# Layer 2's products of the plain sums as three 16-bit matmuls instead of one in fp32, with their copies moved

## The chip, the core and the metric

One Trainium2 core runs the kernel. The metric is device time in microseconds (us); of a kernel that is timed, the median of several runs stands. The profile is one more execution, recorded by the hardware profiler. Engines: TensorE (PE; its weight loads are PEld), VectorE (DVE), ScalarE (ACT), GpSimd (POOL) and SyncE (SP).

## What is computed

Four graph layers on one node matrix x (3327 x 256) and one 0/1 matrix adj (3327 x 3327). Layer 2 of the four is the one that is changed:

```python
# layer 2 (x is the normalized output of layer 1; adj_a = adj_b = adj)
type_sum_a = adj_a @ x
type_sum_b = adj_b @ x
attn_a = sigmoid(concat([type_sum_a, x], 1) @ Wa.T + ba)
attn_b = sigmoid(concat([type_sum_b, x], 1) @ Wb.T + bb)
h = x @ W_sa
scores = (h @ a_left)[:, None] + (h @ a_right)[None, :]
e = where(adj_a != 0, exp(-leaky_relu(scores, 0.01)), 0)
x_a = (e / (sum(e, 1) + 1e-5)) @ h
x_b = adj_b @ (x @ W_gcnb) + b_gcnb
return sigmoid(attn_a * x_a + attn_b * x_b)
# x = layernorm(x + layer2(x)), and so for each of the four layers
```

Layer 4 divides by the row sums of adj, which come out of layer 2's products too; layer 3 needs the column counts ("degrees").

## The kernel before

The nodes are 26 blocks of 128 (NB), padded to 3328. The whole of adj lies turned in SBUF as 8-bit numbers (adj_t), and x as a pair of 16-bit parts, high and low (xs). The code counts layers from 0, so that layer1 there is layer 2 here.

Layer 2 goes over the destination nodes in 7 chunks (CH): six of 512 and one of 256, the narrow one. Each chunk has 13 steps (Q), each over two source blocks; they are numbered from 0, so the second step is step 1. For a chunk TensorE makes two sums: the plain sums adj @ x in PSUM pair PZ (plain_step, L892, 8 matmuls a step) and the weighted sums in pair PA (weighted_step, L909, 12 matmuls a step). In the first chunk plain and weighted steps alternate; later the plain steps run three ahead, so that a chunk ends with three weighted steps, and the next begins with three plain ones, which overwrite PZ.

The weights of a step come out of a small pipeline: exponentials (ScalarE, L471), two steps ahead; mask (VectorE, L1370), one ahead; high, the 16-bit copy (ScalarE, L539); low, its remainder (VectorE, L1388). A step may run up to four ahead of TensorE. In the first chunk ScalarE and VectorE also split x for the plain sums (x_high, middle_block; x_low), and from step 6 on ScalarE has a degree sum in most steps (degrees, L588), which reads half a row block of adj_t and writes a copy that nobody reads into the tile spill.

When a chunk's plain sums are done, ScalarE copies them to zt (take_z, L617), in the second chunk's third step and in the second step of the later ones; the weighted sums go to ut (take_ut, L624) in the fourth step. The next chunk's first plain step waits for the one, its first weighted step for the other. Then come the products with the weights (attention_products, L875): for each unit of two blocks and each block, zt against wg (W_gcnb, Wa, Wb and a column that gives the row sums: 259 columns) and ut against wsa (257 columns), both in fp32. A unit's products fill the four banks of quad, so they wait until VectorE has mixed the unit before (unit_mix, L1435). Between lie unit_columns (L1405), tanh_gates, unit_coefs and weigh_plain. There are 13 units; units 10, 11 and 12 end in or behind the narrow chunk, unit 12 behind the first step of layer 3.

Layers 1 and 3 already make such products from 16-bit parts (L828, L967): ScalarE writes a high part scaled by ZS, VectorE the remainder, and the weights lie as three 16-bit parts, scaled by a power of two that a maximum over all partitions gives (weight_scale, L1132; the maximum over partitions is a partition_all_reduce on GpSimd, L402 and L447).

Each engine runs its own instruction stream in the order in which it is written; semaphores are all that couples them.

## Time and profile before

| | |
|---|---|
| median of 3 runs | 898.8 us (898.46 to 899.26) |
| the profiled execution | 898.43 us, its span 896.4 us |
| TensorE busy | 859.8 us (96%) |
| VectorE / ScalarE / GpSimd busy | 586.1 / 465.1 / 124.5 us |
| granted TensorE clock, mean | 0.997 |

The span runs from the first to the last instruction; 2.0 us lie around it. A busy share is a mean over all stages, and matmuls are pipelined, so how much a change saves is read from the stage that it is in: whether TensorE waits there, and for whom. An operation of a group carries the line of the kernel and, as out<-in, the tiles' names; zone is one large tile that holds the weights of the pipeline, t1 and others. PE rows of the chain are exclusive times; those of the timeline include the time until the last result is out, so neighbours overlap.

### The profile page before, as it was taken

To read this page: it belongs to the slowest core of one execution; us is meant where nothing else is said; L and a number is where in the kernel's file an instruction comes from. 1 tells how busy PE (TensorE), PEld (TensorE's weight loads), DVE (VectorE), ACT (ScalarE), POOL (GpSimd) and SP (SyncE) were. 2 spreads that over 40 slices of the span, in tenths; PEclk is the share of its full clock that TensorE was granted. 3 is DMA by queue.
4 is the path that set the end of the run, shared out by engine and by line. 5 is a ranking of instruction groups with operands and counts; after the bars stand their busy time and mean duration, and the time that the engine had idled before them with its cause. 6 is when DMAs were issued, how large, how long until landed. Compare 5 with 4: busy or idle time off the path is not lost. (4 is left out here: it accounts for less than half of the span.)

```text
span 896.4 us, 13949 instructions
## 1 busy us (share of the span) xinstructions
PE 859.8 (96%) x5260; PEld 534.5 (60%) x5260; DVE 586.1 (65%) x1566; ACT 465.1 (52%) x631; POOL 124.5 (14%) x275
## 2 busy tenths in 40 slices
PE   1989999999999999999999999999999999999996
PEld 1878888985445455545545554587455555575565
DVE  5677878779884766766776787676534334465434
ACT  2657556656896958958777788653100000000122
POOL 1001101102000130232122012121200000010222
PEclk9999999999999999999999999999999999999998
DMA  9999676411010010100100000000000000000111
GB/s 318 306 275 425 267 261 249 115 14 30 13 13 1 1 13 1 13 1 0 13 1 1 7 1 0 4 2 1 0 1 1 1 1 1 1 2 1 34 56 65
DMA packets 23693, 56.13 MB, mean 63 GB/s; under 512 B 8269, under 2 KB 17099, under 8 KB 21067
## 3 DMA queue, kind: packets, MB, share of 16 engines
q1 hardware_dynamic: 23626, 55.24, 19.1%
q8 instruction: 41, 0.67, 0.3%
q14 instruction: 26, 0.21, 0.1%
HBM read 51.81 MB, written 3.42 MB: 62 GB/s over the span
## 5 line engine op out<-in xcount | busy, mean ns | idle before, releaser
L921 PE MATMUL sum<-zone,xs 128*128 128x512 f16 (+1 forms) x1092 | 232.0, 364 | 0.5 <-DVE zt L1165 0.5
L814 PE MATMUL sum<-adj_t,xs 128*128 128x256 fp8e4 (+1 forms) x1688 | 228.0, 292 | 0.7 <-DVE adj_t L1226 0.7
L814 PEld LDWEIGHTS sum<-adj_t,xs 128*128 128x128 f16 x1688 | 164.4, 98 | 48.6 <-issue 1.0
L921 PEld LDWEIGHTS sum<-zone,xs 128*128 128x128 f16 x1092 | 106.8, 98 | 113.0 <-DVE zt L1165 1.0
L1392 DVE TENSOR_TENSOR zone<-zone 128x1024 f16<-128x1024 f32 (+1 forms) x91 | 104.3, 1146 | 96.7 <-ACT zone L545 96.7
L904 PE MATMUL sum<-adj_t,xs 128*128 128x512 fp8e4 (+1 forms) x728 | 158.9, 364 | 0.0
L545 ACT ACTIVATE zone<-zone 128x1024 f16<-128x1024 f32 (+1 forms) x91 | 90.1, 990 | 92.6 <-PE sum L921 83.9
L1382 DVE SCALAR_TENSOR_TENSOR zone<-zone,columns,adj_t 128x512 f32<-128x512 f32 (+1 forms) x182 | 120.8, 705 | 0.8 <-issue 0.7
L904 PEld LDWEIGHTS sum<-adj_t,xs 128*128 128x128 f16 x728 | 71.2, 98 | 73.9 <-ACT zt L622 0.2
L481 ACT ACTIVATE zone<-slb,columns 128x512 f32<-128x512 f32 (+1 forms) x182 | 114.5, 677 | 0.3
L386 POOL TENSOR_TENSOR little<-little 128x2 f32<-128x2 f32 x52 | 15.9, 306 | 615.9 <-DVE little L1238 364.6
L814 PE MATMUL sum<-adj_t,zone 128*128 128x512 fp8e4 (+1 forms) x392 | 82.6, 364 | 0.0
L595 ACT ACTIVATE spill<-adj_t 128x1664 bf16<-128x1664 fp8e4 x52 | 81.8, 1573 | 0.0
L1049 PE MATMUL sum<-adj_t,zone 128*128 128x512 fp8e4 (+1 forms) x416 | 75.9, 339 | 0.0
L725 ACT ACTIVATE slb<-quad 128x512 f32<-128x512 f32 x13 | 7.8, 597 | 129.9 <-PE quad L977 129.9
L814 PEld LDWEIGHTS sum<-adj_t,zone 128*128 128x128 f16 x392 | 38.4, 98 | 37.3
L1049 PEld LDWEIGHTS sum<-adj_t,zone 128*128 128x128 f16 x416 | 40.7, 98 | 31.7
L511 ACT ACTIVATE adj_t<-zone 128x3328 uint8<-128x3328 f32 x18 | 53.5, 2970 | 1.6 <-DMA zone<-in_adj_dram 1.6
L388 POOL TENSOR_TENSOR little<-little,mhalf 128x2 f32<-128x2 f32 x52 | 40.4, 777 | 4.1
L1235 DVE BATCH_NORM_STATS2 little<-x 128x6 f32<-128x256 f32 x104 | 38.6, 413 | 0.0
L745 ACT ACTIVATE x<-x,little 128x256 f32<-128x256 f32 x26 | 14.2, 593 | 41.3 <-POOL little L398 41.3
L1671 DVE SCALAR_TENSOR_TENSOR x<-quad,columns,x 128x256 f32<-128x256 f32 x26 | 11.8, 483 | 34.4 <-PE quad L995 34.4
(190 smaller groups left out, 859.2 us busy)
## 6 DMA issues: line engine op xcount, KB each, us to landing
zone<-in_adj_dram SPq DMA_DIRECT2D x19, 1663.5 KB, 8.2
adj_t<-in_adj_dram SPq DMA_DIRECT2D x4, 1600.0 KB, 8.7
out_dram<-x SPq DMA_DIRECT2D x6, 512.0 KB, 2.9
x<-in_x_dram SPq DMA_DIRECT2D x2, 1280.0 KB, 7.8
zone<-in_adj_dram SPq DMA_DIRECT2D x2, 832.0 KB, 8.6
zone<-in_adj_dram SPq DMA_DIRECT2D x2, 831.5 KB, 11.9
slb<-sl_rows SPq DMA_DIRECT2D x6, 256.0 KB, 4.7
zone<-in_adj_dram SPq DMA_DIRECT2D x1, 1455.6 KB, 8.1
```

Source lines behind the costliest of these rows:

```text
L388: g.tensor_tensor(out=rstd[:, 2 * place:2 * place + 2], in0=ve[:, :], in1=mhalf[:, 0:2], op=ALU.pow).then_inc(signal, 1)
L481: ins = a.activation(wf[:, g % WFS, mi, 0:width], slb[:, c % 2, 0:width], ACT.Exp, scale=-0.99, bias=wbias[:, 2 * q + mi:2 * q + mi + 1])
L511: a.activation(bytes_row[k % 2], raw[:, slot, :].rearrange("p (c n) -> p c n", c=Q), ACT.Copy).then_inc(cast_done, 1)
L545: a.activation(wr[:, g % WRS, 0, :, 0:width], wf[:, g % WFS, :, 0:width], ACT.Copy).then_inc(w_high, 1)
L595: a.activation(spill[:, :], adj_t[:, m, part * (NP // 2):(part + 1) * (NP // 2)], ACT.Copy, scale=1.0 / EDGE, accum_out=degp[:, part * NB ...
L814: ins = mm(bank[:, f, 0:width], parts[:, 2 * q + mi, part, f * P:(f + 1) * P], adj_t[:, 2 * q + mi, start:start + width], start=(is_first ...
L904: ins = mm(PZ[:, f, 0:width], xs[:, 2 * q + mi, part, f * P:(f + 1) * P], adj_t[:, 2 * q + mi, c * WIDE:c * WIDE + width], start=(q == 0 a ...
L921: ins = mm(PA[:, f, 0:width], xs[:, 2 * q + mi, part, f * P:(f + 1) * P], wr[:, g % WRS, wpart, mi, 0:width], start=(q == 0 and mi == 0 an ...
L1049: ins = mm(pairs[u % 2][:, at // WIDE, 0:w], us[:, 2 * q + mi, part, :], adj_t[:, 2 * q + mi, start + at:start + at + w], start=(first(q) ...
L1235: v.bn_stats(st[:, b, :], x32[:, n + b, :]).then_inc(st_done, 1)
L1382: ins = v.scalar_tensor_tensor(out=wf[:, g % WFS, mi, 0:width], in0=wf[:, g % WFS, mi, 0:width], scalar=wcap[:, 2 * q + mi:2 * q + mi + 1] ...
L1392: v.tensor_tensor(wr[:, g % WRS, 1, :, 0:width], wf[:, g % WFS, :, 0:width], wr[:, g % WRS, 0, :, 0:width], ALU.subtract).then_inc(w_low, 1)
```

## The change

Six edits belong together.

1. The weights wg are scaled by a power of two and split into three 16-bit parts (w1_parts, in the tile spill), in steps 1, 5 and 6 of the first chunk: maximum (VectorE, GpSimd), a chain of column instructions (VectorE), high part (ScalarE), remainder and a scaled copy (VectorE).
2. take_z writes the high part at scale ZS, and take_low1 on VectorE the remainder. TensorE waits for z_low instead of zt_ready.
3. take_z stands in the second step of every chunk, take_ut in the third. Right behind the loop, take_z and take_low1 come first.
4. The product with wg is three 16-bit matmuls for each half of the inner dimension.
5. The degree sums write their unread copy, as 8-bit numbers, over wg, since spill is taken; the first of them waits for w1_rest.
6. The scale is taken out where quad is read; the row sums take a second instruction. The load of b1row into spill waits for the last products.

```diff
 GpSimd
             shifted_deviation(HALVES - 1, 0, cshift[:, :])
+            pool.wait_ge(s1_made, 1)
+            g.partition_all_reduce(s1col[:, 1:2], s1col[:, 0:1], P, bass.bass_isa.ReduceOp.max).then_inc(s_pool, 1)
 SyncE
-            sp.wait_ge(deg_part, 2 * NB)
+            sp.wait_ge(prod_done, 2 * NB)
             sp.dma_start(b1row, b31.partition_broadcast(P)).then_inc(b1_loaded, 16)
 ScalarE
                 if k == 0:
+                    act.wait_ge(w1_rest, 2)
                     act.wait_ge(adj_padded, 1)
...
-                a.activation(spill[:, :], adj_t[:, m, part * (NP // 2):(part + 1) * (NP // 2)],
-                             ACT.Copy, scale=1.0 / EDGE, accum_out=degp[:, part * NB + m:part * NB + m + 1]).then_inc(deg_part, 1)
+                a.activation(wg_bytes, adj_t[:, m, part * (NP // 2):(part + 1) * (NP // 2)],
+                             ACT.Copy, scale=1.0 / EDGE, saturate=False, accum_out=degp[:, part * NB + m:part * NB + m + 1]).then_inc(deg_part, 1)
...
-                a.activation(zt[:, :, 0:width], PZ[:, :, 0:width], ACT.Copy).then_inc(zt_ready, 1)
+                a.activation(z16[:, 0, :, 0:width], PZ[:, :, 0:width], ACT.Copy, scale=ZS).then_inc(zt_ready, 1)
...
+                        if q == 5:
+                            act.wait_ge(s1_made, 7)
+                            a.activation(w1_parts[:, 0, :, 0:D + 2], wg[:, :, 0:D + 2], ACT.Copy,
+                                         scale=s1col[:, 3:4]).then_inc(w1_high, 1)
...
-                    if c > 0 and q == (2 if c == 1 else 1):
+                    if c > 0 and q == 1:
                         take_z(c - 1)
-                    if c > 0 and q == 3:
+                    if c > 0 and q == 2:
                         take_ut(c - 1)
...
             layer1()
+            take_z(CH - 1)
             unit_parts(STEPS)
-            take_z(CH - 1)
 TensorE (attention_products; plain_step and layer 3's first chunk change their wait in the same way)
-                pe.wait_ge(zt_ready, ZT1 + c + 1)
+                pe.wait_ge(z_low, c + 1)
...
-                        mm(quad[:, 2 * b, 0:D + 3], zt[:, k, at:at + P], wg[:, k, :], start=(k == 0), stop=(k == 1))
+                        for i, (part, wpart) in enumerate(((0, 0), (0, 1), (1, 2))):
+                            mm(quad[:, 2 * b, 0:D + 3], z16[:, part, k, at:at + P], w1_parts[:, wpart, k, :],
+                               start=(k == 0 and i == 0), stop=(k == 1 and i == 2))
 VectorE
+            def gate_weights(n):
+                if n == 1:
+                    v.tensor_reduce(s1col[:, 0:1], wg[:, :, 0:D + 2], AX.XY, ALU.max, apply_absolute_value=True).then_inc(s1_made, 1)
+                    v.memset(w1_parts[:, 0, :, D + 2:D + 3], 0.5).then_inc(w1_rest, 1)
+                    v.memset(w1_parts[:, 1, :, D + 2:D + 3], 0.0)
+                if n == 5:
+                    weight_scale(s1col, s1_made, 2, XS * ZS)
+                if n == 6:
+                    dve.wait_ge(w1_high, 1)
+                    v.scalar_tensor_tensor(out=w1_parts[:, 1, :, 0:D + 2], in0=wg[:, :, 0:D + 2], scalar=s1col[:, 3:4],
+                                           in1=w1_parts[:, 0, :, 0:D + 2], op0=ALU.mult, op1=ALU.subtract).then_inc(w1_rest, 1)
+                    dve.wait_ge(w1_rest, 1)
+                    v.tensor_scalar(w1_parts[:, 2, :, :], w1_parts[:, 0, :, :], ZS, None, ALU.mult).then_inc(w1_rest, 1)
+
+            def take_low1(c):
+
+                width = widths(c)
+                dve.wait_ge(zt_ready, ZT1 + c + 1)
+                v.scalar_tensor_tensor(out=z16[:, 1, :, 0:width], in0=z16[:, 0, :, 0:width], scalar=-1.0 / ZS,
+                                       in1=PZ[:, :, 0:width], op0=ALU.mult, op1=ALU.add).then_inc(z_low, 1)
...
                 v.tensor_scalar(rowsum[:, 2 * unit:2 * unit + 2], quad[:, 0::2, D + 2:D + 3].rearrange("p b o -> p (b o)"),
-                                MAGIC, MAGIC, ALU.add, ALU.subtract).then_inc(rows_summed, 1)
+                                2.0 / (D * XS * SHIFT * ZS), MAGIC, ALU.mult, ALU.add).then_inc(rows_summed, 1)
...
+                dve.wait_ge(rows_summed, 2 * unit + 1)
+                v.tensor_scalar(rowsum[:, 2 * unit:2 * unit + 2], rowsum[:, 2 * unit:2 * unit + 2], MAGIC, None,
+                                ALU.subtract).then_inc(rows_summed, 1)
...
+                if 0 < c < CH and q == 1:
+                    take_low1(c - 1)
...
+            take_low1(CH - 1)
             unit_parts(STEPS + 1)
```

(s1_made counts one for the maximum and one for each link of the scale, so the wait for 7 is for the sixth link. weight_scale has two links more for this layer.)

Where instructions move, the order of each engine shows it. Line numbers of the changed kernel are higher by 3 to 45: its L550, L486, L473, L601, L628 and L635 are high, exponentials, x_high, degrees, take_z and take_ut. First ScalarE, in steps 5 and 6 of the first chunk, before:

```order
L468 ACTIVATE xs<-x 128x2x256
L545 ACTIVATE zone<-zone 128x1024 [waits step_done,masked]
L481 ACTIVATE zone<-slb,columns 128x512 [waits w_low]
L481 ACTIVATE zone<-slb,columns 128x512
L468 ACTIVATE xs<-x 128x2x256
L595 ACTIVATE spill,degp<-adj_t 128x1664 [waits unpacked,adj_padded]
```

And after:

```order
L473 ACTIVATE xs<-x 128x2x256
L682 ACTIVATE spill<-wg,little 128x2x258 [waits s1_made]
L550 ACTIVATE zone<-zone 128x1024 [waits step_done,masked]
L486 ACTIVATE zone<-slb,columns 128x512 [waits w_low]
L486 ACTIVATE zone<-slb,columns 128x512
L473 ACTIVATE xs<-x 128x2x256
L601 ACTIVATE wg,degp<-adj_t 128x1664 [waits unpacked,adj_padded,w1_rest]
```

The high part of the weights stands ahead of step 6's high copy, and the first degree sum has one more semaphore to wait for. ScalarE at the start of the second chunk, before:

```order
L545 ACTIVATE zone<-zone 128x1024 [waits step_done,masked]
L481 ACTIVATE zone<-slb,columns 128x512 [waits w_low]
L481 ACTIVATE zone<-slb,columns 128x512
L622 ACTIVATE zt<-sum 128x1024 [waits prod_done,z_done]
L545 ACTIVATE zone<-zone 128x1024 [waits step_done,masked]
L481 ACTIVATE zone<-slb,columns 128x512 [waits w_low]
L481 ACTIVATE zone<-slb,columns 128x512
L629 ACTIVATE ut<-sum 128x1024 [waits prod_done,step_done]
```

The high copy ahead of L622 is the third step's there. After, L628 follows the second step's:

```order
L550 ACTIVATE zone<-zone 128x1024 [waits step_done,masked]
L486 ACTIVATE zone<-slb,columns 128x512 [waits w_low]
L486 ACTIVATE zone<-slb,columns 128x512
L628 ACTIVATE zt<-sum 128x1024 [waits prod_done,z_done]
L550 ACTIVATE zone<-zone 128x1024 [waits step_done,masked]
L486 ACTIVATE zone<-slb,columns 128x512 [waits w_low]
L486 ACTIVATE zone<-slb,columns 128x512
L635 ACTIVATE ut<-sum 128x1024 [waits prod_done,step_done]
```

Both copies moved up by one high copy and two exponentials. Last, VectorE right behind the loop, where unit 11's columns (L1410 to L1423) begin, before:

```order
L1392 TENSOR_TENSOR zone<-zone 128x2x256 [waits w_high]
L1410 TENSOR_TENSOR little<-little 128x4 [waits xab_dots,cols_act]
L1414 SCALAR_TENSOR_TENSOR little<-quad,little 128x4 [waits prod_done,cols_made]
L1416 TENSOR_TENSOR little<-quad,columns 128x2
L1419 TENSOR_TENSOR zone<-quad,biasg 128x256 x2
L1420 TENSOR_SCALAR columns<-quad 128x2
L1423 RECIPROCAL little<-little 128x2 [waits cols_made]
```

And after:

```order
L1428 TENSOR_TENSOR zone<-zone 128x2x256 [waits w_high]
L1182 SCALAR_TENSOR_TENSOR zt<-zt,sum 128x2x256 [waits zt_ready]
L1446 TENSOR_TENSOR little<-little 128x4 [waits xab_dots,cols_act]
L1450 SCALAR_TENSOR_TENSOR little<-quad,little 128x4 [waits prod_done,cols_made]
L1452 TENSOR_TENSOR little<-quad,columns 128x2
L1455 TENSOR_TENSOR zone<-quad,biasg 128x256 x2
L1456 TENSOR_SCALAR columns<-quad 128x2
L1459 RECIPROCAL little<-little 128x2 [waits cols_made]
L1461 TENSOR_SCALAR columns<-columns 128x2 [waits rows_summed]
```

The remainder (L1182), which waits for ScalarE's copy, stands ahead of the columns, and a second instruction of the row sums behind them.

## Rows read from the trace of the kernel before

**Rows 1.** Stage table: us, then busy time (instructions) of each engine, TensorE clock, DMA
```profile
228.40:264.70 36.30, 36.30 (x170) 16.36 (x168) 30.74 (x41) 35.99 (x50) 0.00 (x0) 1.00 0.10 14
```

**Rows 2.** Chain that ended last: start us, us, engine, tile, line, count
```profile
622.20 0.88 PE quad L887 x4
...
654.16 1.32 PE quad L967 x12
```

**Rows 3.** Timeline, first chunk: start us, us, engine, line, operation, count [idle, releaser]
```profile
228.49 1.06 ACT L545 ACTIVATE zone<-zone 128x1024 f16<-128x1024 f32 x1 [2.35 <-DVE zone L1382]
...
229.50 0.68 DVE L1190 SCALAR_TENSOR_TENSOR xs<-x,xs 128x512 f16<-128x512 f32 x1
229.62 1.33 ACT L481 ACTIVATE zone<-slb,columns 128x512 f32<-128x512 f32 x2
...
230.86 0.62 ACT L468 ACTIVATE xs<-x 128x512 f16<-128x512 f32 x1
231.38 1.57 ACT L595 ACTIVATE spill<-adj_t 128x1664 bf16<-128x1664 fp8e4 x1
```

**Rows 4.** Groups by line and form: count | busy us, mean ns | idle before
```profile
L1172 DVE SCALAR_TENSOR_TENSOR zt<-zt,sum 128x1024 f16<-128x1024 f16 x6 | 7.3, 1221 | 21.6 <-ACT zt L464 21.6
...
L1571 DVE SCALAR_TENSOR_TENSOR zone<-w,little,zone 128x512 f16<-128x512 f32 x1 | 0.8, 754 | 0.0
...
L713 ACT ACTIVATE zone<-w,little 128x512 f16<-128x512 f32 x1 | 0.7, 727 | 6.1 <-DVE little L1145 6.1
...
L1562 DVE TENSOR_REDUCE little<-w 128x1 f32<-128x512 f32 x1 | 0.7, 685 | 0.0
...
L1172 DVE SCALAR_TENSOR_TENSOR zt<-zt,sum 128x512 f16<-128x512 f16 x1 | 0.7, 681 | 0.0
```

**Rows 5.** Timeline, VectorE: first and last link of a weight scale in layer 1
```profile
33.84 0.14 DVE L1142 TENSOR_SCALAR little<-little 128x1 f32<-128x1 f32 x1
...
34.79 0.15 DVE L1147 TENSOR_SCALAR little<-little 128x1 f32<-128x1 f32 x1
```

**Rows 6.** Timeline, first chunk to second
```profile
261.26 1.06 ACT L545 ACTIVATE zone<-zone 128x1024 f16<-128x1024 f32 x1
...
263.63 1.00 ACT L622 ACTIVATE zt<-sum 128x1024 f32<-128x1024 f32 x1
...
264.77 5.34 PE L904 MATMUL sum<-adj_t,xs 128*128 128x512 fp8e4 x24
```

**Rows 7.** Timeline, second chunk to third
```profile
325.13 1.00 ACT L622 ACTIVATE zt<-sum 128x1024 f32<-128x1024 f32 x1
...
327.87 5.34 PE L904 MATMUL sum<-adj_t,xs 128*128 128x512 fp8e4 x24
```

**Rows 8.** Timeline, end of layer 2
```profile
612.45 0.16 DVE L1414 SCALAR_TENSOR_TENSOR little<-quad,little 128x4 f32<-128x4 f32 x1 [3.32 <-PE quad L889]
...
613.05 4.09 PE L921 MATMUL sum<-zone,xs 128*128 128x256 f16 x36
...
613.25 0.60 ACT L622 ACTIVATE zt<-sum 128x512 f32<-128x512 f32 x1 [4.33 <-PE sum L904]
...
620.21 1.11 PE L887 MATMUL quad<-wg,zt 128*128 128x259 f32 x4 [1.35 <-DVE zone L1441]
```

**Rows 9.** Timeline, GpSimd: last step ahead of the new reduction, and an old reduction
```profile
221.31 0.52 POOL L398 TENSOR_TENSOR little<-little 128x2 f32<-128x2 f32 x1
...
639.75 0.38 POOL L445 PARTITION_ALL_REDUCE little<-little  x1 [5.86 <-issue]
```

**Rows 10.** Timeline, TensorE at the start and the end of the kernel
```profile
20.29 1.92 PE L814 MATMUL sum<-adj_t,xs 128*128 128x256 fp8e4 x8
...
24.26 1.04 PE L814 MATMUL sum<-adj_t,xs 128*128 128x256 fp8e4 x8
...
888.07 1.13 PE L995 MATMUL quad<-w,zt 128*128 128x256 f32 x4 [0.47 <-ACT zt L737]
```

**Rows 11.** Stage table behind the last matmul; 0.50 is the granted clock
```profile
891.00:892.00 1.00, 0.00 (x0) 0.00 (x0) 0.00 (x0) 0.00 (x0) 0.84 (x3) 0.50 0.46 158
```

More of the change, by code:

```diff
@@ L129, in piece @@
             return ap if len(shape) == 1 else ap.rearrange("p (a b) -> p a b", a=shape[0])
-        s0col, s2col = piece(6), piece(6)
+        s0col, s1col, s2col = piece(6), piece(8), piece(6)
         vcol, kcol, mxc, mxp, bab, scu = piece(4), piece(4), piece(4), piece(3), piece(2), piece(7)
@@ L172, in four_graph_layers @@
         w0_parts = [tile.bitcast(F16).rearrange("p (k d) -> p k d", k=2) for tile in (biasg[:, :], t[:, 1, :], w02[:, 0, 0:D])]
+        w1_parts = spill[:, 0:6 * (D + 3)].bitcast(F16).rearrange("p (j k d) -> p j k d", j=3, k=2)
+        wg_bytes = wg[:, :, :].rearrange("p k d -> p (k d)").bitcast(F8)[:, 0:NP // 2]
         w2_parts = zone[:, 2 * NB * P:2 * NB * P + 6 * (D + 1)].bitcast(F16).rearrange("p (j k d) -> p j k d", j=3, k=2)
@@ L193, in four_graph_layers @@
         zlo_ready, s0_made, s2_made, s_pool = sem("zlo_ready"), sem("s0_made"), sem("s2_made"), sem("s_pool")
+        s1_made, w1_high, w1_rest, z_low, rows_scaled = sem("s1_made"), sem("w1_high"), sem("w1_rest"), sem("z_low"), sem("rows_scaled")
         w0_high, w0_rest, w2_high, w2_rest = sem("w0_high"), sem("w0_rest"), sem("w2_high"), sem("w2_rest")
@@ L427, in degree_roots @@
                 two = slice(2 * p, 2 * p + 2)
-                pool.wait_ge(rows_summed, p + 1)
+                pool.wait_ge(rows_summed, 2 * p + 2)
                 column(g.tensor_scalar(r3[:, two], rowsum[:, two], 1.0, None, ALU.add))
@@ L882, in attention_products @@
                     pe.wait_ge(y_done, NB)
-                    pe.wait_ge(w1_centered, 4)
+                    pe.wait_ge(w1_rest, 3)
                 for b in range(2):
@@ L899, in plain_step @@
                 if q == 0 and c > 0:
-                    pe.wait_ge(zt_ready, ZT1 + c)
+                    pe.wait_ge(z_low, c)
                 for mi in range(2):
@@ L998, in layer2 @@
                 if first(c):
-                    pe.wait_ge(zt_ready, ZT2)
+                    pe.wait_ge(z_low, CH)
                     spots = {0: lambda: attention_products(HALVES - 1), 4: weight_sums}
@@ L1147, in weight_scale @@
                 link(v.tensor_scalar(col[:, 5:6], col[:, 2:3], 2.0 ** -14 / factor, None, ALU.mult))
+                if signal is s1_made:
+                    link(v.tensor_scalar(col[:, 6:7], col[:, 3:4], ZS, None, ALU.mult))
+                    link(v.tensor_scalar(col[:, 7:8], col[:, 5:6], 0.5, None, ALU.mult))
+            def gate_weights(n):
[16 more added lines that the diff above has]
+                                       in1=PZ[:, :, 0:width], op0=ALU.mult, op1=ALU.add).then_inc(z_low, 1)
             def first_weights_max():
@@ L1366, in center_gates @@
                 dve.wait_ge(w2_loaded, 64)
-                v.tensor_scalar(biasg[:, :], biasg[:, :], XS, None, ALU.mult).then_inc(prep_read, 1)
+                v.tensor_scalar(biasg[:, :], biasg[:, :], s1col[:, 4:5], None, ALU.mult).then_inc(prep_read, 1)
                 dve.wait_ge(prep_read, 1)
@@ L1413, in unit_columns @@
                 dve.wait_ge(prod_done, NB + 2 * unit + 2)
-                v.scalar_tensor_tensor(out=gate[:, two, :], in0=quad[:, 0::2, D:D + 2], scalar=1.0 / XS, in1=xab[:, two, :],
+                v.scalar_tensor_tensor(out=gate[:, two, :], in0=quad[:, 0::2, D:D + 2], scalar=s1col[:, 5:6], in1=xab[:, two, :],
                                        op0=ALU.mult, op1=ALU.add).then_inc(gate_pre, 1)
@@ L1428, in unit_coefs @@
                 dve.wait_ge(gate_tanh, unit + 1)
-                v.tensor_scalar(coef[:, two, :], gate[:, two, :], 1.0, 0.5 / XS, ALU.add, ALU.mult).then_inc(q_read, 1)
+                v.tensor_scalar(coef[:, two, :], gate[:, two, :], 1.0, s1col[:, 7:8], ALU.add, ALU.mult).then_inc(q_read, 1)
                 dve.wait_ge(biased, 2 * unit + 2)
@@ L1432, in unit_coefs @@
                 dve.wait_ge(cols_made, 4 + 3 * unit + 3)
-                v.tensor_tensor(coef[:, two, 0], coef[:, two, 0], den[:, two], ALU.mult).then_inc(coef_done, 1)
+                v.scalar_tensor_tensor(out=coef[:, two, 0], in0=coef[:, two, 0], scalar=s1col[:, 6:7], in1=den[:, two],
+                                       op0=ALU.mult, op1=ALU.mult).then_inc(coef_done, 1)
             def unit_mix(unit):
@@ L1521, in _ @@
                     first_chunk(n)
+                    gate_weights(n)
                 if n == Q - 1:
@@ L1564, in _ @@
             v.memset(w2_parts[:, 1, :, D:D + 1], 0.0)
-            weight_scale(s2col, s2_made, 2, XS * ZS)
+            weight_scale(s2col, s2_made, 3, XS * ZS)
             v.tensor_scalar(degb[:, :], degb[:, :], s2col[:, 5:6], None, ALU.mult).then_inc(cols_dve, 1)
```

## The prediction

> **What bounds the kernel now.** I read the stage table first, then the chain of waits, then the timeline at the places that the change touches. In layer 2 of the network TensorE runs nearly without a gap: in 228.4 to 264.7 it is busy 36.30 of 36.30 us, and ScalarE 35.99 of 36.30 [rows 1]. So a microsecond less on TensorE is a microsecond off the time, as long as what feeds it stays early; and the reader is to see that in the first chunk ScalarE has no slack at all. The groups by line give the prices of single instructions, and the timeline gives what each step was late or early by.
>
> **What the change removes.** Per block, the product of the plain sums is two fp32 matmuls, recorded as 4 passes: 0.88 us [rows 2]. After, it is six 16-bit matmuls. Layer 3 of the network does the same with 257 columns, 12 of them for two blocks in 1.32 us [rows 2], so 0.66 us a block and 0.67 with 259 columns. 26 blocks x 0.21 = **5.5 us less on TensorE**, all in a stretch where it is the bound.
>
> **What it adds in the first chunk.** The weights have to be scaled and split first. VectorE, in step 1, gets an absolute maximum over 512 elements (0.69 us [rows 4]) and two tiny memsets, 0.8 us together. It had no gap from there to step 5, so step 5's x_low, which ended at 229.50 + 0.68 = 230.18 [rows 3], ends at 231.0. Behind it comes the chain of eight dependent column instructions; five such spacings take 34.79 - 33.84 = 0.95 us [rows 5], so 0.19 each; ScalarE's wait is for the sixth, at 231.0 + 1.15 = 232.2. Is GpSimd's maximum there by then? Its preceding instruction ended at 221.31 + 0.52 = 221.8 [rows 9], 0.8 later now; the reduction at the end of the layer stood 5.86 us idle first [rows 9], a switch of its program, so it is ready near 228.8: hidden by 2.2 us, and one for one on what follows if it takes longer.
>
> ScalarE in step 5 waits for this, makes the high part (0.73 us [rows 4], to 232.9) and only then does step 6's high copy, which stood at 228.49 [rows 3]. Then exponentials and x_high (1.33 and 0.62 us less overlap [rows 3]) end at about 235.65. The first degree sum, at 231.38 [rows 3], writes into the tile of the weights and so waits for the remainder: VectorE's step 6 does x_low (0.68, behind x_high), then the remainder (0.75 [rows 4]), ending at 237.1. ScalarE's degree sum starts at **237.15 instead of 231.38: 5.8 us late**. Two of ScalarE's waits meet the one stretch where it has nothing to give.
>
> From there ScalarE works without idle time to the copy of the plain sums at 263.63 [rows 1, 6]. The copy moves one step up, ahead of a high copy and two exponentials (263.63 - 261.26 = 2.37 us [rows 6]): start 263.63 + 5.8 - 2.4 = 267.0, end 268.0. The new remainder on VectorE takes 1.22 us [rows 4] and a hand-over 0.1 on each side: TensorE gets the next chunk's first plain step at 269.5, where before it started at 264.77, right behind its last weighted step [rows 6]. **+4.8 us**. Lateness of less than 1 us in steps 7 and 9 lies inside this, not beside it. Bounds: if VectorE and ScalarE had the lead that later chunks have, 0; if the switch on GpSimd takes 3 us more, 5.6.
>
> **The other chunk starts.** There ScalarE is paced by TensorE, so the order of events is the same each time: copy 325.13 to 326.13, next plain step at 327.87 [rows 7]. The copy was 1.74 us early; 0.1 + 1.22 + 0.15 of it is now used by the remainder, and 0.27 us is left. I take **0** for these four and for the narrow one. Without that cover each 0.1 us costs 0.5 us in all. VectorE's columns of the second unit go 2.2 us later there; it stood idle for more than that behind them, as the following high copies wait for TensorE.
>
> **The end of the layer.** TensorE's products of the last unit wait for VectorE's mix of the unit before, which already costs 1.35 us of idle TensorE at 620.21 [rows 8]. The chain to this mix started with the gate columns at 612.45, 0.6 us before TensorE's last plain step ended at 613.05 [rows 8]. Now VectorE's stream has take_low1 ahead of the columns, and this waits for ScalarE's copy (613.25 to 613.85 [rows 8]): it runs from 613.95 for 0.68 us [rows 4], the first column instruction and a hand-over take 0.2, and the gate columns start at 614.8 on the same scale. 2.3 us later, plus 0.1 for the second instruction of the row sums: **+2.4 us** on an already waiting TensorE. Bounds: 0 (if the chain is not what it waits for) and 2.6. The moved tanh of ScalarE is done before VectorE asks for it.
>
> **Small parts.** The second row-sum instruction is 0.1 us in 13 units and matters once more, in the narrow chunk, where VectorE runs full into the products of unit 11: +0.1. The degree sums cost the same with 8-bit output by their element count. SP's load of b1row moves from before to behind the last products; what reads it comes only behind the degree columns and the weights of layer 3, so no one waits. x_low, exponentials and layers 3 and 4 are unchanged.
>
> **Sum.** -5.5 + 4.8 + 2.4 + 0.1 = +1.8 us against the profiled execution, 898.4 + 1.8 = 900.2. That execution is 0.4 under the median of the runs shown, so I forecast **900.6 us**. By 0.2%, about what a measurement can tell here, this is just at the edge of slower.
>
> **Rivals.**
> The clock of TensorE falls in a pause (slower). TensorE would stand about 4 us at the first chunk's end and about 3.7 at 620. In this profile its pauses inside the run are short (1.35 us [rows 8]) and cost no clock. But after its last matmul, which ended at 889.20, the granted clock is 0.50, that is 1.2 GHz, in 891 to 892 [rows 10, 11]. What the lower level costs shows at the start: eight matmuls took 1.92 us at 20.29 and 1.04 at 24.26 [rows 10]. The 3.97 us between these two starts hold two such groups with their transposes, which take about 1.1 us each at the full clock: 1.8 us lost. One fall gives 902.4, both 904.2. It decides if a pause reaches the length that lets the clock drop, which lies somewhere between 1.35 and 4 us or above.
> The Trainium skill, "TensorE: Matmul & The Clock Gate", section "Why this matters for your kernels", says the same in general: pauses between bursts of matmuls, once long enough, put the array back to half clock. If its rule bites at both pauses the sum is +5.4 instead of +1.8; no row of this case has a pause of this length in mid-run.
>
> The first chunk has more lead than I read (faster). If ScalarE's lateness is made good before the boundary, that stall is 0 and the time 898.8 - 5.5 + 2.4 + 0.1 = 895.8. Against it: ScalarE's 35.99 of 36.30 us [rows 1].
>
> Only the end stall is missing: 898.8 - 5.5 + 4.8 + 0.1 = 898.2. For it: the change puts the copy early; against it: the idle 1.35 us already there.
>
> The cover at the four wide boundaries is too thin, or the GpSimd switch late: 0.3 us x 4, or up to 0.8, so 901.4 to 902.6. That the change doesn't do what it says would be the fp32 passes remaining, which the instruction order excludes.
>
> **Chances.** Forecast 0.42, its own range 899.2 to 902.0; a fall of the clock 0.24; thin cover or late switch 0.12; end stall missing 0.09; lead in the first chunk 0.13. Faster than 897.0: 0.14. Slower than 900.6: half of the forecast's 0.42 plus 0.24 and 0.12, taken as 0.56. Within: 0.30. The range takes in the missing end stall and one fall of the clock with a little more: 897.6 to 903.8.
>
> **What would show it.** TensorE's products of the plain sums at 0.11 us a matmul, 26 x 0.67 us. ScalarE's wait for VectorE of 3 to 4 us in step 5 and of 1.5 us ahead of the first degree sum; TensorE idle for about 4 us ahead of the second chunk's first plain step, and 3.7 us ahead of the last unit's products; no wait at the other chunk starts. The granted clock at 1.00 behind both pauses says the first rival is wrong. If the first pause is under 2 us, my reading of ScalarE's saturation is wrong and the kernel is faster.

## The result: 903.6 us, and the profile after

| kernel | median us (lowest to highest) | runs | granted clock, profiled run |
|---|---|---|---|
| before | 898.84 (898.14 to 899.26) | 6 | 0.997 |
| after | 903.58 (902.26 to 904.88) | 6 | 0.992 |

The changed kernel is slower: the ratio is 1.0057, with a 95% interval of 1.0047 to 1.0067, or 4.7 us where 1.8 were forecast. The profiled execution took 903.46 us (span 901.6), against 898.43 before. The place where ScalarE was to have no slack comes first, in the timeline of the kernel after, first chunk of layer 2 (start us, us, engine, line; in brackets the idle time before it and what ended it). In this execution everything up to layer 2 was 0.78 us earlier than in [rows 3].

```profile
227.76 0.78 POOL L420 PARTITION_ALL_REDUCE little<-little  x1 [6.08 <-issue]
...
229.96 0.14 DVE L1154 TENSOR_SCALAR little<-little 128x1 f32<-128x1 f32 x1
...
231.09 0.73 ACT L682 ACTIVATE spill<-wg,little 128x516 f16<-128x516 f32 x1 [5.10 <-DVE little L1159]
...
233.89 0.61 ACT L473 ACTIVATE xs<-x 128x512 f16<-128x512 f32 x1
235.93 1.59 ACT L601 ACTIVATE wg<-adj_t 128x1664 fp8e4<-128x1664 fp8e4 x1 [1.43 <-DVE spill L1173]
```

GpSimd's maximum is there at 228.54, ahead of the first of the eight links at 229.96, so the 6.08 us for which it stood idle first, with nothing that the profile shows it waiting for, are hidden. ScalarE waits 5.10 us for the scale, where the same engine had waited 2.35 us for something else before [rows 3], and 1.43 us for the remainder of the weights. The first degree sum starts at 235.93, or 236.7 on the scale of before, instead of 231.38. Then TensorE, at the start of the second chunk, with its weighted steps (L933) and plain steps (L916):

```profile
261.76 2.75 PE L933 MATMUL sum<-zone,xs 128*128 128x512 f16 x12
268.18 8.03 PE L916 MATMUL sum<-adj_t,xs 128*128 128x512 fp8e4 x24 [3.67 <-DVE zt L1182]
276.04 2.75 PE L933 MATMUL sum<-zone,xs 128*128 128x512 f16 x12
```

And the stage table of the kernel after over the same place (stretch, then busy us and instructions of PE, PEld, DVE, ACT and POOL, the granted clock, DMA share, GB/s):

```profile
264.00:266.00 2.00, 0.51 (x3) 0.02 (x1) 2.00 (x4) 2.00 (x4) 0.00 (x0) 1.00 0.58 116
266.00:268.00 2.00, 0.00 (x0) 0.00 (x0) 2.00 (x2) 2.00 (x3) 0.00 (x0) 0.70 0.00 0
268.00:270.00 2.00, 1.82 (x5) 0.73 (x6) 2.00 (x4) 2.00 (x4) 0.00 (x0) 0.50 0.00 0
270.00:272.00 2.00, 2.00 (x7) 0.63 (x6) 2.00 (x4) 2.00 (x3) 0.00 (x0) 0.50 0.00 0
272.00:274.00 2.00, 2.00 (x7) 0.80 (x6) 2.00 (x3) 0.05 (x1) 0.00 (x0) 0.59 0.00 0
274.00:276.00 2.00, 2.00 (x11) 0.88 (x9) 0.37 (x1) 0.00 (x0) 0.00 (x0) 1.00 0.00 0
```

Two things are to be seen. TensorE stands still for 3.67 us. And when it goes on, it does so at a granted clock of 0.50, which is 1.2 of its 2.4 GHz, until about 273.6: the same 24 matmuls take 8.03 us that took 5.34 [rows 6]. The pause moved this place by 268.18 - 264.77 + 0.78 = 4.2 us and the clock by another 2.7.

At the other chunk starts nothing waits: the page's groups of the kernel after give the plain steps 3.7 us of idle time in all, and that is this one pause.

```profile
L916 PE MATMUL sum<-adj_t,xs 128*128 128x512 fp8e4 (+1 forms) x728 | 161.6, 368 | 3.7 <-DVE zt L1182 3.7
```

The end of layer 2, in the timeline of VectorE, then of TensorE, of the kernel after:

```profile
615.42 0.69 DVE L1182 SCALAR_TENSOR_TENSOR zt<-zt,sum 128x512 f16<-128x512 f16 x1 [4.32 <-ACT zt L628]
...
616.21 0.22 DVE L1450 SCALAR_TENSOR_TENSOR little<-quad,little 128x4 f32<-128x4 f32 x1
```

```profile
612.18 0.83 PE L898 MATMUL quad<-spill,zt 128*128 128x259 f16 x6
612.85 1.03 PE L901 MATMUL quad<-wsa,ut 128*128 128x257 f32 x4
...
614.59 4.09 PE L933 MATMUL sum<-zone,xs 128*128 128x256 f16 x36
618.52 1.89 PE L824 MATMUL sum<-adj_t,zone 128*128 128x512 fp8e4 x8
624.30 0.83 PE L898 MATMUL quad<-spill,zt 128*128 128x259 f16 x6 [3.90 <-DVE zone L1481]
...
629.05 5.13 PE L824 MATMUL sum<-adj_t,zone 128*128 128x512 fp8e4 x23
```

The six matmuls of a block take 612.85 - 612.18 = 0.67 us, in place of the 0.88 of [rows 2]. The pause ahead of the last unit's products is 3.90 us, from 1.35 [rows 8]. From there the four groups of products run to 629.05, 4.75 us. Where the clock stays at 1.00, as in experiment 2 below, they take 3.08 us, so 1.67 us are lost. The granted clock in the three windows shows why:

```profile
624.00:626.00 2.00, 1.70 (x9) 1.47 (x10) 2.00 (x5) 2.00 (x5) 0.00 (x0) 0.80 0.00 0
626.00:628.00 2.00, 2.00 (x9) 1.37 (x8) 0.63 (x2) 0.10 (x1) 0.00 (x0) 0.50 0.00 0
628.00:630.00 2.00, 2.00 (x9) 1.20 (x9) 0.67 (x4) 0.21 (x1) 0.00 (x0) 0.85 0.00 0
```

The sum against before, at the place where layer 3 goes on behind these products, which is this row of the timeline of the kernel before:

```profile
623.78 4.48 PE L814 MATMUL sum<-adj_t,zone 128*128 128x512 fp8e4 x20
```

629.05 - 623.78 = 5.3 us late. Behind the second chunk's first plain step it was 6.1 (276.04 against 264.77 + 5.18 = 269.95), of which 2.7 clock. In the next 20 blocks 4.1 us were gained (the narrow chunk's first plain step came at 582.22, before at 580.25). The last six blocks gave 1.5 more (the four groups of a unit take 3.07 us in place of 3.56). The pauses ahead of units 10 and 11 took 0.6 of it back: 1.14 us in place of 0.86, as the row below shows, and 0.30 us (at 610.64) where there was none. Then 2.55 of pause and 1.67 of clock were added.

```profile
591.82 0.83 PE L898 MATMUL quad<-spill,zt 128*128 128x259 f16 x6 [1.14 <-DVE zone L1481]
```

### The profile page after: what moved, and what is told of

Read it like the earlier page. It is cut to its first block and busy times, and to the rows that moved or that the text cites. A ratio compares the mean times of both kernels' runs of the same rounds, so it can differ in the third digit from the quotient of the medians.

```text
span 901.6 us, 14093 instructions
## 1 busy us (share of the span) xinstructions
PE 859.2 (95%) x5312; PEld 529.6 (59%) x5312; DVE 601.1 (67%) x1599; ACT 466.3 (52%) x632; POOL 125.1 (14%) x276
## 5 line engine op out<-in xcount | busy, mean ns | idle before, releaser
L933 PE MATMUL sum<-zone,xs 128*128 128x512 f16 (+1 forms) x1092 | 232.0, 364 | 0.6 <-DVE zt L1201 0.5
L933 PEld LDWEIGHTS sum<-zone,xs 128*128 128x128 f16 x1092 | 106.6, 98 | 113.5 <-DVE zone L1428 1.3
L916 PE MATMUL sum<-adj_t,xs 128*128 128x512 fp8e4 (+1 forms) x728 | 161.6, 368 | 3.7 <-DVE zt L1182 3.7
L550 ACT ACTIVATE zone<-zone 128x1024 f16<-128x1024 f32 (+1 forms) x91 | 90.1, 991 | 86.2 <-PE sum L933 75.9
L916 PEld LDWEIGHTS sum<-adj_t,xs 128*128 128x128 f16 x728 | 71.8, 99 | 79.9 <-DVE zt L1182 4.2
L486 ACT ACTIVATE zone<-slb,columns 128x512 f32<-128x512 f32 (+1 forms) x182 | 114.6, 677 | 0.6
L601 ACT ACTIVATE wg<-adj_t 128x1664 fp8e4<-128x1664 fp8e4 x52 | 81.9, 1574 | 1.4 <-DVE spill L1173 1.4
```

The source lines that it names most:

```text
L486: ins = a.activation(wf[:, g % WFS, mi, 0:width], slb[:, c % 2, 0:width], ACT.Exp, scale=-0.99, bias=wbias[:, 2 * q + mi:2 * q + mi + 1])
L550: a.activation(wr[:, g % WRS, 0, :, 0:width], wf[:, g % WFS, :, 0:width], ACT.Copy).then_inc(w_high, 1)
L601: a.activation(wg_bytes, adj_t[:, m, part * (NP // 2):(part + 1) * (NP // 2)], ACT.Copy, scale=1.0 / EDGE, saturate=False, accum_out=degp[ ...
L916: ins = mm(PZ[:, f, 0:width], xs[:, 2 * q + mi, part, f * P:(f + 1) * P], adj_t[:, 2 * q + mi, c * WIDE:c * WIDE + width], start=(q == 0 a ...
L933: ins = mm(PA[:, f, 0:width], xs[:, 2 * q + mi, part, f * P:(f + 1) * P], wr[:, g % WRS, wpart, mi, 0:width], start=(q == 0 and mi == 0 an ...
```

## The experiments

The theory: the products became cheaper as forecast; two pauses took that back, one of them because ScalarE waits in a stretch without slack; and half clock behind both pauses made the remaining 3 to 4 us. The rivals: the pauses alone did it and the clock cost nothing on the path; the fall of the clock belongs to the new products and not to the pauses; ScalarE's added work, not its waits, makes the first pause. Every kernel was timed beside the kernel before on the same chip, which took 898.84 us beside experiments 1, 3, 5 and 6, 898.65 beside 4, 7 and the version with all three edits of 9, and 898.36 beside 2, 8 and the version without edit 5. A comparison between kernels of different groups carries these differences of up to 0.5 us. The edits are to the changed kernel unless said.

**1. Filling the first pause.** Products of no use keep TensorE at work while it waits:

```diff
                 if q == 0 and c > 0:
+                    if c == 1:
+                        for _ in range(14):
+                            mm(quad[:, 0, 0:WIDE], xs[:, 0, 0, 0:P], adj_t[:, 0, 0:WIDE], start=True, stop=True)
                     pe.wait_ge(z_low, c)
```

> The changed kernel with 14 extra matmuls of 512 columns (about 3.0 us of TensorE work, into a free bank, read by nobody) ahead of TensorE's wait for the plain sums at the start of the second chunk. They lie inside the pause of 3.7 us. Theory A (the granted clock falls because TensorE stands still, and TensorE then runs at half clock while it is the bound): the clock stays at 1.00 there, the 24 plain matmuls behind the pause take 5.3 instead of 8.0 us, and the kernel is 2.7 us faster than the changed one, about 900.9. Theory B (ScalarE's lateness paces this stretch anyway, so the clock costs nothing): no change, about 903.6. Theory C (the slow plain matmuls come from something else than a pause, such as contention with the new VectorE work): they stay at 8.0 us, about 903.6.

Measured: 901.44 us (900.08 to 902.62). Timeline of TensorE in this kernel, L914 being the added products:

```profile
263.11 2.75 PE L936 MATMUL sum<-zone,xs 128*128 128x512 f16 x12
265.70 3.18 PE L914 MATMUL quad<-adj_t,xs 128*128 128x512 fp8e4 x14
269.52 5.35 PE L919 MATMUL sum<-adj_t,xs 128*128 128x512 fp8e4 x24 [0.64 <-DVE zt L1185]
```

Everything up to here was 1.35 us later in this execution than in the changed kernel's, so the plain step came no earlier (269.52 - 1.35 = 268.17, against 268.18). It took 5.35 us instead of 8.03, at a granted clock of 1.00. More work on TensorE made the kernel 2.1 us faster, where 2.7 were expected. That is the clock, and the rival by which it costs nothing is out.

**2. Filling both pauses.** The same, and besides, ahead of the last unit's products:

```diff
+                if unit == HALVES - 1:
+                    pe.wait_ge(gate_pre, unit)
+                    pe.wait_ge(biased, 2 * unit)
+                    pe.wait_ge(rows_summed, 2 * unit - 1)
+                    for _ in range(16):
+                        mm(quad[:, 0, 0:WIDE], xs[:, 0, 0, 0:P], adj_t[:, 0, 0:WIDE], start=True, stop=True)
                 pe.wait_ge(z_low, c + 1)
```

> The changed kernel with 14 products of no use (512 columns each, into a bank that nobody needs then) in the first pause of TensorE and 16 in the second, so that it stands still at neither place and nothing comes earlier. Theory 1 (of the changed kernel's 4.7 us, 4.3 are the half clock behind the two pauses): granted clock 1.00 behind both, the 24 matmuls in 5.35 us and the last unit's products 1.6 us shorter; 903.6 - 2.7 - 1.6 = 899.3, within 0.5 us of the kernel before. Rival (with the first pause alone filled the kernel had 901.4; the second fall costs the median less than the 1.6 us of the profiled execution, since it is not in every execution): 900.5 to 901.4.

Measured: 900.33 us (899.42 to 901.24), ratio 1.0018 (1.0009 to 1.0027). TensorE at the end of layer 2 in this kernel:

```profile
618.62 3.62 PE L893 MATMUL quad<-adj_t,xs 128*128 128x512 fp8e4 x16
622.68 0.83 PE L904 MATMUL quad<-spill,zt 128*128 128x259 f16 x6 [0.45 <-DVE zone L1490]
...
625.76 6.42 PE L824 MATMUL sum<-adj_t,zone 128*128 128x512 fp8e4 x29
```

The granted clock is 1.00 at both places; the products of the last unit take 625.76 - 622.68 = 3.08 us. With neither stall shortened, about 3 of the 4.7 us are gone. What is left over the kernel before is 2.0 us by the medians and 1.6 by the ratio (0.8 to 2.4), and the forecast's sum without the clock was 1.8. The time, 900.33, lies by the rival (900.5 to 901.4) and not by the theory (899.3): the two falls cost 2.8 us by the medians, each taken against the kernel before beside it, or 3.5 by the ratios, and not the 2.7 + 1.7 = 4.4 of the one profiled execution.

**3. No wait for the weights.** The degree sums get a place of their own for the output that nobody reads, so that the first of them need not wait for the remainder of the weights:

```diff
-                    act.wait_ge(w1_rest, 2)
...
-                a.activation(wg_bytes, adj_t[:, m, part * (NP // 2):(part + 1) * (NP // 2)],
+                a.activation(dump, adj_t[:, m, part * (NP // 2):(part + 1) * (NP // 2)],
```

> The changed kernel with a place of its own for the unread copy of the degree sums, so that ScalarE does not wait for VectorE's remainder of the weights in step 6 (1.43 us). Theory A: ScalarE is 1.4 us earlier from there to the copy of the plain sums, the pause at the start of the second chunk goes from 3.7 to about 2.3 us: 1.4 us faster if the clock still falls (902.2), 4.1 if it holds (899.5). Theory B (ScalarE's order of work does not carry to the copy): no change, about 903.6.

Measured: 900.73 us (899.81 to 902.67). TensorE in this kernel:

```profile
266.39 7.04 PE L917 MATMUL sum<-adj_t,xs 128*128 128x512 fp8e4 x24 [2.50 <-DVE zt L1183]
```

The pause is 1.17 us shorter, nearly what ScalarE had waited (1.43). The clock fell all the same, behind 2.50 us, and took 7.04 - 5.34 = 1.7 us. The median lies between the two that were expected.

**4. Weights prepared later as well.** Both of ScalarE's waits leave the stretch without slack:

```diff
-                        if q == 5:
+                        if q == 11:
                             act.wait_ge(s1_made, 7)
...
-                if n == 1:
+                if n == 6:
                     v.tensor_reduce(s1col[:, 0:1], ...
-                if n == 5:
+                if n == 10:
                     weight_scale(s1col, s1_made, 2, XS * ZS)
-                if n == 6:
+                if n == 11:
                     dve.wait_ge(w1_high, 1)
```

> The changed kernel with the degree sums' unwanted output in a place of its own (no wait for the weights) and with the preparation of the weights later in the first chunk: maximum in step 6, the links of the scale in step 10, ScalarE's high part in step 11. Theory 1 (ScalarE's two waits in a stretch without slack make the first pause, and the pause the fall of the clock there): the pause ahead of the second chunk's first plain step is under 0.5 us, its 24 matmuls take 5.35 us again; the profiled 903.5 loses 4.2 and 2.7 and becomes about 896.6, with the pause of 3.9 us and its fall at the end of the layer still there. Rival (ScalarE's own added work of 0.7 us and the remainder behind the copy would leave a pause wherever the waits are, as the 2.50 us did without the second wait): pause of 2 to 2.5 us, 899 to 900.7.

Measured: 897.71 us (896.47 to 899.10, 11 runs), ratio 0.9989 (0.9980 to 0.9997). ScalarE and TensorE in this kernel:

```profile
252.41 0.71 ACT L683 ACTIVATE spill<-wg,little 128x516 f16<-128x516 f32 x1
...
263.05 2.75 PE L934 MATMUL sum<-zone,xs 128*128 128x512 f16 x12
263.25 1.02 ACT L629 ACTIVATE zt<-sum 128x1024 f16<-128x1024 f32 x1 [0.44 <-PE sum L917]
...
265.64 5.34 PE L917 MATMUL sum<-adj_t,xs 128*128 128x512 fp8e4 x24
...
619.07 0.83 PE L899 MATMUL quad<-spill,zt 128*128 128x259 f16 x6 [3.89 <-DVE zone L1482]
...
622.14 10.52 PE L825 MATMUL sum<-adj_t,zone 128*128 128x512 fp8e4 x48
```

The high part costs the same 0.7 us, yet no pause is left, and ScalarE even waits for TensorE ahead of its copy. So it was the waits and not the work: with the same work later in the chunk, the rival's pause of 2 to 2.5 us did not come. The median is 5.9 us under the changed kernel: 4.2 of pause and part of the fall. The second pause is as long as ever, but in this execution, one of the fastest of the eleven (896.56 us), the clock stayed at 1.00 behind it: the four groups took 622.14 - 619.07 = 3.07 us.

**5. The end: the columns first.** The two statements behind the loop change places:

```diff
-            take_low1(CH - 1)
             unit_parts(STEPS + 1)
+            take_low1(CH - 1)
```

> The changed kernel with VectorE's gate columns of unit 11 ahead of the last remainder again, behind the loop. Theory A: the columns start 2.3 us earlier, the pause of TensorE ahead of the last unit's products shrinks from 3.9 to about 1.5 us, and the clock no longer falls there (another 1.6 us): 4.0 us faster than the changed kernel, about 899.6. If only the pause shrinks and the clock still falls: about 901.3. Rival: the mix is late for another reason (GpSimd, the tanh behind the copy on ScalarE): under 0.5 us, about 903.3.

Measured: 901.83 us (899.91 to 902.42). TensorE in this kernel:

```profile
623.09 0.83 PE L898 MATMUL quad<-spill,zt 128*128 128x259 f16 x6 [2.58 <-DVE zone L1481]
```

VectorE between the columns and the rest of its chain:

```profile
615.14 0.17 DVE L1461 TENSOR_SCALAR columns<-columns 128x2 f32<-128x2 f32 x1
615.52 0.69 DVE L1182 SCALAR_TENSOR_TENSOR zt<-zt,sum 128x512 f16<-128x512 f16 x1 [0.21 <-ACT zt L628]
616.13 0.75 DVE L1489 SCALAR_TENSOR_TENSOR x<-zone,x 128x256 f32<-128x256 f32 x2
```

And its stage table:

```profile
624.00:626.00 2.00, 2.00 (x8) 1.34 (x7) 1.42 (x4) 0.89 (x3) 0.00 (x0) 0.50 0.00 0
```

The pause shrinks by 1.3 of the 2.55 us, not to the 1.35 of before. The rest is in the rows of VectorE: the remainder (L1182), with its wait for ScalarE's copy, now stands between the columns and the rest of the chain, and keeps L1489 for about 0.9 us. No run took it out of there. The clock fell here too, so the median is where only a shorter pause was expected (901.3), and not at 899.6.

**6. The end: the last unit's products one step later.** In layer 3's first chunk, so that 16 more of its matmuls (3.45 us, which the expectation counts as two steps) stand ahead of them:

```diff
-                    spots = {0: lambda: attention_products(HALVES - 1), 4: weight_sums}
+                    spots = {1: lambda: attention_products(HALVES - 1), 4: weight_sums}
```

> The changed kernel with the last unit's products two steps of layer 3 later on TensorE (3.45 us of work that is ready fills the pause). Theory A: the pause of 3.9 us shrinks to 0.5 and the clock stays up: 3.4 + 1.6 = 5.0 us faster than the changed kernel, about 898.6. Without a part of the clock: 3.4 us, about 900.2. Rival: the unit's later chain becomes the bound at the end of layer 3's first chunk (steps that wait for xs): less than 3.4 us gained, and TensorE waits there.

Measured: 897.87 us (895.88 to 899.57, 11 runs). TensorE in this kernel:

```profile
268.69 5.35 PE L916 MATMUL sum<-adj_t,xs 128*128 128x512 fp8e4 x24 [3.66 <-DVE zt L1182]
...
622.12 0.83 PE L898 MATMUL quad<-spill,zt 128*128 128x259 f16 x6 [0.44 <-DVE zone L1481]
```

The second pause is all but gone, with the fall behind it. The first is there with its 3.66 us, and in this execution, the second fastest of the eleven (896.21 us), it did not cost the clock: 5.35 us, at 1.00.

**7. The pause alone, in the kernel before.** ScalarE makes the first copy of the plain sums two or four times more than needed; no new products, no new waits elsewhere. With two:

```diff
+                if c == 0:
+                    for i in range(2):
+                        a.activation(zt[:, :, 0:width], PZ[:, :, 0:width], ACT.Copy).then_inc(extra, 1)
+                        act.wait_ge(extra, i + 1)
                 a.activation(zt[:, :, 0:width], PZ[:, :, 0:width], ACT.Copy).then_inc(zt_ready, 1)
```

> The kernel before, in which ScalarE makes the first chunk's copy of the plain sums three times in a row instead of once: a pause of TensorE of about 2.1 us at the second chunk's first plain step and nothing else. Theory 1 (the clock can fall from about 2.5 us of pause on, in some executions): 1.00 behind it, 24 matmuls in 5.35 us, 898.8 + 2.1 = 900.9. Rival (any pause of that order costs the clock at this place): 0.5 in the windows behind it, 7 to 8 us for the 24 matmuls, 902.6 to 903.6. Rival (the lateness is made good later in the chunk, as ScalarE is then paced by TensorE): 898.8 to 899.5.

> The same with five copies instead of one: a pause of about 4.3 us. Theory 1: the clock is at 0.50 behind it in most executions, the 24 matmuls take about 8 us, 898.8 + 4.3 + 2.7 = 905.8. Rival (the fall belongs to the changed kernel's other activity and not to the pause): 5.35 us for the 24 matmuls and 903.1.

Measured: 900.33 us with two and 904.19 us (903.77 to 905.22) with four. TensorE with two, then with four:

```profile
267.33 5.35 PE L909 MATMUL sum<-adj_t,xs 128*128 128x512 fp8e4 x24 [1.86 <-ACT zt L627]
```

```profile
268.62 6.96 PE L909 MATMUL sum<-adj_t,xs 128*128 128x512 fp8e4 x24 [3.98 <-ACT zt L627]
```

With two, the pause of 1.86 us costs 1.68 us and the clock stays. With four, 3.98 of pause and 6.96 - 5.34 = 1.62 of clock make 5.6, and 904.19 - 898.65 = 5.5 were measured; the pauses came out shorter than the 2.1 and 4.3 us expected. So a pause costs the clock in the kernel before too, and the fall does not belong to the new products; its price was expected at 2.7 and is 1.6 here.

**8. The move undone.** First chunk's copy, remainder and copy of the weighted sums stand where the copies stood before:

```diff
-                    if c > 0 and q == 1:
+                    if c > 0 and q == (2 if c == 1 else 1):
                         take_z(c - 1)
```

and likewise for the other two.

> The changed kernel with the first chunk's copy, remainder and copy of the weighted sums one step later, as the copies stood before. Theory 1 (ScalarE paces this place; the move up saves its high copy and two exponentials): the first pause grows from 3.67 by 2.4 to 6.0 us, and the time from 903.6 to 905.9. Rival (ScalarE waits elsewhere in the next steps, so that the order is worth nothing): 903.6, pause 3.7.

Measured: 906.64 us (906.20 to 907.54, 4 runs), 3.1 more than the changed kernel, or 3.5 with each taken against the kernel before beside it. The pause grew by 2.45 us:

```profile
271.53 7.40 PE L916 MATMUL sum<-adj_t,xs 128*128 128x512 fp8e4 x24 [6.12 <-DVE zt L1182]
```

So the move up was worth what the forecast gave it in pause (2.4), and this part of the change is a gain. The profiled execution is 906.21 - 903.46 = 2.75 us longer: 2.45 of pause, less 0.6 of clock (2.1 us lost behind this pause, 2.7 in the changed kernel), and 0.97 that it was late already ahead of all that the edit touches (a plain step of the first chunk that stood at 212.20 stands at 213.17). Why the medians lie 3.1 to 3.5 us apart stays open.

**9. Versions that beat both kernels.** Edits 4 and 6 together, and edits 4, 5 and 6 together:

> The weights prepared later and the last unit's products one step later, but the last remainder still ahead of the last unit's columns. Theory 1 (one step later hides the whole chain, so that the order of the columns no longer counts, as the pause was 0.44 us in that order): 892.1 to 892.5. Rival (the 1.3 us that the other order won at the end come on top): 893.4.

> The kernel of the run before, and besides the last unit's columns ahead of the last remainder and the last unit's products one step later in layer 3. Theory 1: no pause over 0.5 us is left and no fall of the clock: 896.6 less 3.5 for the second pause and 1.6 for its fall, so 891.5; under 893 in any case, against 898.8 before: the 5.4 us of the cheaper matmuls and a little of the 1.35 us pause of the kernel before come through. Rival (the gains of the two places do not add, as the lateness moves into layer 3): 894 to 896.

Measured: 892.21 us (891.60 to 892.70) without edit 5 and 892.06 us (891.53 to 892.92) with it; ratios to the kernel before 0.9927 (0.9913 to 0.9940) and 0.9928 (0.9916 to 0.9941). TensorE in the version with all three:

```profile
264.73 5.34 PE L917 MATMUL sum<-adj_t,xs 128*128 128x512 fp8e4 x24
...
612.37 5.34 PE L825 MATMUL sum<-adj_t,zone 128*128 128x512 fp8e4 x24
617.55 0.83 PE L899 MATMUL quad<-spill,zt 128*128 128x259 f16 x6
```

No pause is left at either place. The gain of 6.6 us is about what the terms give: 5.6 of the products and the 1.35 us pause that the kernel before had, less the 0.6 ahead of units 10 and 11, which are still there (1.14 and 0.29 us). Once the products stand a step later, the order of the columns makes no difference that could be measured.

## Why the prediction fell short, point by point

The time lay in the range and on the side that was held likeliest, but the size was wrong: 4.7 us instead of 1.8. That it lay in the range was luck: the range was drawn for one fall of the clock, the profile shows two, and for two the prediction had 904.2, outside it. **The step that failed is the one that kept the clock out of the sum.** The prediction put "The clock of TensorE falls in a pause" among the rivals, with a chance of 0.24, and its own forecast, without it, at 0.42. It happened at both places. Experiments 1 and 2 show the cost: with both pauses filled the kernel takes 900.33 us, 1.6 to 2.0 more than the kernel before, and 1.8 was forecast. In the profiled execution the terms without the clock come to -5.6 + 4.2 + 2.55 + 0.6 = 1.75 us, and the clock to 4.4 on top. The reading that failed was that mid-run pauses of 1.35 us without a loss say something for pauses of 4 us; the row that bore on those, the clock of 0.50 in 891 to 892, which is 1.8 to 2.8 us behind the last matmul [rows 11], was quoted and given too little weight. The rule of the Trainium skill, "TensorE: Matmul & The Clock Gate", section "Why this matters for your kernels", that pauses between bursts of matmuls put the array back to half clock, agrees with ten of the twelve pauses of 2.5 us and more in the table below, and not with the two of 3.66 and 3.89 us behind which the clock stayed at 1.00.

- Cheaper products, -5.5 us: right. 0.67 us a block, and 4.12 us gained over 20 blocks, 0.206 each; 5.6 over all 26.
- First chunk to second, +4.8 us: 4.2. The links were right and each a little early: on the scale of before, the degree sum came at 236.7 (237.15 was forecast), the copy at 266.6 (267.0), the plain step at 269.0 (269.5). It began with the chain of the scale, at 229.96 + 0.78 = 230.7 in place of 231.0, as VectorE's work in step 1 took 0.6 us and not 0.8. ScalarE's wait in step 5 was put at 3 to 4 us and was 5.10: its own numbers put the scale 232.2 - 228.49 = 3.7 us behind the old start of the high copy, and this lateness, not the whole wait, is what its sum used. Experiments 3, 4 and 8 show the mechanism, ScalarE's two waits and the move against them.
- GpSimd's maximum, hidden: right. It stood idle for 6.08 us first (5.86 was taken) and was ready 1.4 us ahead, where 2.2 were forecast. That a switch of its program fills this time no run shows.
- Other chunk starts, 0: right.
- End of the layer, +2.4 us: 2.55. With the remainder behind the columns (experiment 5) 1.3 us of it came back; about 0.9 of the other half is the remainder standing ahead of the rest of VectorE's chain, by that run's rows.
- Small parts, +0.1: 0.6, by the pauses ahead of units 10 and 11.
- Price of one fall, 1.8 us, taken from the start of the kernel: 2.7 and 1.7 in the profiled execution, 1.6 in experiment 7; the two together 2.8 to 3.5 in the median. Two of the three single prices agree with 1.8 and the first pause's does not. The 1.8 came from the start of the kernel and not from a pause, so the agreement is in part luck. What failed was to leave the term out of the sum.

## What to carry to other kernels

Ask of each wait that a change adds not only how long it is, but whether the engine behind it has slack there and whether TensorE stands still at its end: a preparation that is needed late belongs in a stretch where its engine waits anyway. When a stall of some microseconds on TensorE is forecast, put the lower clock behind it into the sum and not among the rivals: here it came behind ten of twelve pauses of 2.5 us and more. Whether a slower result is the clock's doing can be told in one run, by filling the pause with products of no use.

## What the runs showed that was not expected

The fall of the clock is not decided by the length of the pause alone. The pauses of TensorE in the profiled executions, and what followed:

| kernel | first pause: us, clock, lost | second pause: us, clock, lost |
|---|---|---|
| after | 3.67, 0.50, 2.7 | 3.90, 0.50, 1.7 |
| 1 | filled | 3.89, 0.50, 1.7 |
| 2 | filled | filled |
| 3 | 2.50, 0.52, 1.7 | 3.90, 0.50, 1.6 |
| 4 | none | 3.89, 1.00, 0 |
| 5 | 3.66, 0.50, 1.4 | 2.58, 0.50, 1.7 |
| 6 | 3.66, 1.00, 0 | 0.44, 1.00, 0 |
| 7, two copies | 1.86, 1.00, 0 | 1.35, 1.00, 0 |
| 7, four copies | 3.98, 0.52, 1.6 | 1.35, 1.00, 0 |
| 8 | 6.12, 0.50, 2.1 | 3.91, 0.50, 1.7 |

"Clock" is the lowest granted clock of a 2 us window behind the pause, and "lost" the time of the 24 matmuls less 5.34 us, or that of the last unit's products less 3.08 us. Pauses of 2.50 and 2.58 us cost the clock and pauses of 3.66 and 3.89 us, in other executions, did not: the first pause of experiment 6 is that of the changed kernel and of experiment 5, with the same work around it. None of 1.86 us or less did.

The falls do not come in every execution. The mean granted clock of each execution bears this out in experiment 6, whose only long pause is the first. Four of its eleven executions had a mean clock of 0.997 or 0.998 and took 895.88 to 897.24 us. The other seven had 0.992 to 0.995 and took 897.79 to 899.57. In experiment 5 two executions had 0.996 and took 899.91 and 900.40 us, and three had 0.992 and took 901.83 to 902.42. The changed kernel had 0.991 to 0.994 in all six, and the kernel before never less than 0.995 in its runs beside the experiments. The mean does not say where the clock was low. The place comes from the one profile of experiment 6, which belongs to the faster group and shows no fall. With four copies in experiment 7 mean clock (0.993 to 0.996) and time do not go together, so this is evidence and no proof. How far the executions lie apart does not tell it alone: 3.7 us in experiment 6 and 2.6 in experiment 4, but also 2.9 with two copies in experiment 7, whose profile shows no fall (eleven executions each). What decides a fall stays open.

The longest pause, 6.12 us, cost less behind it (2.1 us) than the 3.67 us one (2.7). What a fall costs is set by how much of the stretch at the lower clock TensorE works through. In the changed kernel the granted clock was 0.70 in 266 to 268 us and 0.59 in 272 to 274, so at two levels of 1.00 and 0.50 it was low from about 266.8 to 273.6, and TensorE went on at 268.18: 5.4 us at half clock, 2.7 lost. In experiment 8 the windows below, the first of them without any matmul, put the low stretch at about 268.9 to 275.7, and TensorE went on at 271.53: 4.2 us at half clock, 2.1 lost.

```profile
268.00:270.00 2.00, 0.00 (x0) 0.00 (x0) 2.00 (x3) 2.00 (x3) 0.00 (x0) 0.72 0.00 0
...
274.00:276.00 2.00, 2.00 (x7) 0.74 (x6) 1.26 (x2) 0.00 (x0) 0.00 (x0) 0.57 0.00 0
```
